# A two-layer graph network on one core: products scaled out of PSUM by VectorE into two running sums, instead of evicted by ScalarE to planes that VectorE sums

### What is the reference?

```python
def _rgcn_layer(x, src, dst, edge_type, w_rel, root, bias):
    seg = dst * NUM_REL + edge_type
    sums = jax.ops.segment_sum(x[src], seg, num_segments=N * NUM_REL)
    cnt = jax.ops.segment_sum(jnp.ones(seg.shape, x.dtype), seg, num_segments=N * NUM_REL)
    mean = (sums / jnp.maximum(cnt, 1.0)[:, None]).reshape(N, NUM_REL, -1)
    return jnp.einsum('nrd,rdo->no', mean, w_rel) + x @ root + bias
...
edge_type = jnp.argmax(msg[:, 16:-16], axis=1)
h = jax.nn.relu(_rgcn_layer(x, src, dst, edge_type, w_rel1, root1, b1))
y = _rgcn_layer(h, src, dst, edge_type, w_rel2, root2, b2)
return _layernorm(x + y, axis=-1)
```

### Which lines change?

ScalarE no longer evicts. For each block VectorE multiplies each of the ten products by its reciprocal count straight out of PSUM and adds it to one of two running sums: products 0, 2, 4, 6, 8 to z_a, the others to z_b. A semaphore orders each operation after the one two before it. z_b begins with the bias; z_a begins with the residual in layer 2. VectorE copies the next transposed block (xt_s), adds the root product to z_a, and adds z_a to z_b. This is done one step later than the eviction was, and ahead of the next block's products. ScalarE keeps the clearing of the ring. The residual now has a single place, `base[:, 2]`, for all blocks; before, the last three blocks had three places.

```diff
         x_in = sb("x_in", [P, PER, C])
         xt_s = sb("xt_s", [P, P])
-        prod = sb("prod", [P, R + 4, C])
+        base = sb("base", [P, 3, C])
+        z_a = sb("z_a", [P, C])
+        z_b = sb("z_b", [P, C])
         z_s = sb("z_s", [P, C])
...
         std = sb("std", [P, 1])
         rstd = sb("rstd", [P, 1])
-        PLANES = [(0, R + 2), (1, R + 4)]
-
-        late = attr[:, :, :, :].rearrange("p k j m -> p (k j m)")
-        late = [late[:, n * (R + 4) * C:(n + 1) * (R + 4) * C].rearrange("p (r c) -> p r c", c=C) for n in range(2)]
-
         ps_agg = [ps(f"ps_agg{q}") for q in range(4)]
...
                 def load_resid(b):
                     n = block_rows(b)
-                    if isinstance(b, int) and b >= NBLOCK - 3:
-                        sp.wait_ge(resid_in, b * 16)
-                        if b == NBLOCK - 1:
-                            sp.wait_ge(red_done, b - 2 + NBLOCK)
-                    else:
-                        sp.wait_ge(red_done, b + NBLOCK)
-                    sp.dma_start(planes_of(b)[0:n, R + 2, :], x[bass.ds(b * P, n), :]).then_inc(resid_in, 16)
+                    sp.wait_ge(red_done, b + NBLOCK)
+                    sp.dma_start(base[0:n, 2, :], x[bass.ds(b * P, n), :]).then_inc(resid_in, 16)
 
...
                         if not (first and k < 2):
                             load_resid(s - 2)
-                        if last and k == PER - 1:
-                            load_resid(NBLOCK - 2)
-                            load_resid(NBLOCK - 1)
                         if not (first and k < 3):
                             save_out(s - 3)
+                load_resid(NBLOCK - 2)
                 save_out(NBLOCK - 3)
+                load_resid(NBLOCK - 1)
                 save_out(NBLOCK - 2)
...
             act.dma_start(wall[1][:, :, :], w_rel2.rearrange("r d o -> d r o")).then_inc(weights_in[1], 16)
             act.dma_start(root[1][:, :], root2[:, :]).then_inc(weights_in[1], 16)
-            for plane, b in ((0, b1), (R + 3, b2)):
-                act.dma_start(prod[:, plane, :], b.rearrange("(u o) -> u o", u=1).to_broadcast([P, C])
+            for plane, b in ((0, b1), (1, b2)):
+                act.dma_start(base[:, plane, :], b.rearrange("(u o) -> u o", u=1).to_broadcast([P, C])
                               ).then_inc(bias_in, 16)
...
                     a_.activation(std[:, :], mv[:, 1:2], ACT.Sqrt, bias=eps[:, 0:1]).then_inc(fin_std, 1)
 
-                def take_block(l, b, at):
-                    bb = b + l * NBLOCK
-                    act.wait_ge(rc_done, bb + 1)
-                    if isinstance(b, int) and b == NBLOCK - 1:
-                        act.wait_ge(red_done, bb - 2)
-                    elif not (isinstance(b, int) and (b >= NBLOCK - 3 or l == 0 and b == 0)):
-                        act.wait_ge(red_done, bb)
-                    to = planes_of(b)
-                    for q in range(3):
-                        act.wait_ge(y_ready, bb * 3 + (q + 1))
-                        for c in range(min(4, R - 4 * q)):
-                            r = 4 * q + c
-                            ins = a_.activation(to[:, 2 + r, :], ps_y[q][:, c * C:(c + 1) * C], ACT.Copy,
-                                                scale=rc_s[:, r:r + 1])
-                        if q == 2:
-                            if not (isinstance(b, int) and b == NBLOCK - 1):
-                                a_.copy(xt_s[:, :], ps_y[2][:, 3 * C:4 * C])
-                            ins = a_.copy(to[:, 1, :], ps_y[2][:, 2 * C:3 * C])
-                        ins.then_inc(y_taken, 1)
+                def clear_block(l, b, at):
+                    act.wait_ge(y_ready, (b + l * NBLOCK) * 3 + 3)
                     a_.copy(ring[:, :, at * P:(at + 1) * P], zero_f[:, 0:1].rearrange("p (a u) -> p a u", a=1)
...
                             next_indices(l, i, 2 * k, last)
                             next_indices(l, i, 2 * k + 1, last)
-                            if l == 0 and last and k == PER - 2:
-                                act.wait_ge(attr_used, NBLOCK)
-                                for there in late:
-                                    for plane in (0, R + 3):
-                                        a_.copy(there[:, plane, :], prod[:, plane, :])
-                            if not (first and k < 3) and not (last and k == PER - 1):
+                            if not (first and k < 3):
                                 finish(l, s - 3)
                             if not (first and k < 2):
-                                take_block(l, s - 2, (k - 2) % PER)
-                    finish(l, NBLOCK - 4)
+                                clear_block(l, s - 2, (k - 2) % PER)
+                    for b in (NBLOCK - 3, NBLOCK - 2, NBLOCK - 1):
+                        finish(l, b)
                     for b in (NBLOCK - 2, NBLOCK - 1):
-                        take_block(l, b, b % PER)
-                        finish(l, b - 1)
-                    finish(l, NBLOCK - 1)
+                        clear_block(l, b, b % PER)
 
...
                     dve.wait_ge(fold_done, n + 1)
 
-                def give_reciprocals(l, b):
+                def scale_and_sum(l, b):
+
                     bb = b + l * NBLOCK
-                    dve.wait_ge(y_taken, bb * 3 + 3)
                     if l == 0:
...
                     dve.sem_inc(held, 1)
                     v_.tensor_copy(rc_s[:, :], rc_all[:, bass.ds(b * R, R)]).then_inc(rc_done, 1)
+                    dve.wait_ge(rc_done, bb + 1)
+                    if l == 1:
+                        dve.wait_ge(resid_in, b * 16 + 16)
+                    for q in range(3):
+                        dve.wait_ge(y_ready, bb * 3 + (q + 1))
+                        for c in range(min(4, R - 4 * q)):
+                            r = 4 * q + c
+                            to = (z_a, z_b)[r % 2]
+                            y = ps_y[q][:, c * C:(c + 1) * C]
+                            if r == 4 or r == 8:
+                                dve.wait_ge(z_step, bb * 8 + (3 if r == 4 else 6))
+                            elif r == 5 or r == 9:
+                                dve.wait_ge(y_taken, bb * 3 + (4 if r == 5 else 5))
+                            elif r >= 2:
+                                dve.wait_ge(z_step, bb * 8 + (r - 1 if r < 4 else r - 2))
+                            if l == 0 and r == 0:
+                                ins = v_.tensor_scalar(to[:, :], y, rc_s[:, r:r + 1], None, ALU.mult)
+                            else:
+                                before = to[:, :] if r > 1 else base[:, 2 if r == 0 else l, :]
+                                ins = v_.scalar_tensor_tensor(out=to[:, :], in0=y, scalar=rc_s[:, r:r + 1], in1=before,
+                                                              op0=ALU.mult, op1=ALU.add)
+                            if q < 2 and c == 3:
+                                ins.then_inc(y_taken, 1)
+                            else:
+                                ins.then_inc(z_step, 1)
+                    if not (isinstance(b, int) and b == NBLOCK - 1):
+                        v_.tensor_copy(xt_s[:, :], ps_y[2][:, 3 * C:4 * C])
+                    dve.wait_ge(z_step, bb * 8 + 7)
+                    v_.tensor_tensor(z_a[:, :], ps_y[2][:, 2 * C:3 * C], z_a[:, :], ALU.add).then_inc(y_taken, 1)
 
...
 
                     bb = b + l * NBLOCK
-                    lo, hi = PLANES[l]
-                    dve.wait_ge(y_taken, bb * 3 + 6)
                     if l == 0:
...
                             dve.wait_ge(relu_done, b)
                     else:
-                        dve.wait_ge(resid_in, b * 16 + 16)
                         if not (isinstance(b, int) and b == 0):
...
                         else:
                             dve.wait_ge(relu_done, NBLOCK)
-                    v_.tensor_reduce(out=z_s[:, :], in_=planes_of(b)[:, lo:hi, :].rearrange("p r o -> p o r"),
-                                     op=ALU.add, axis=AX.X).then_inc(red_done, 1)
+                    dve.wait_ge(z_step, bb * 8 + 8)
+                    dve.wait_ge(y_taken, bb * 3 + 6)
+                    v_.tensor_tensor(z_s[:, :], z_a[:, :], z_b[:, :], ALU.add).then_inc(red_done, 1)
                     if l == 1:
...
                             add_oct(l, i, 2 * k + 1, None, k,
                                     s + 2 if l == 0 and not (last and k >= PER - 2) else None)
-                            if not (first and k < 2):
-                                give_reciprocals(l, s - 2)
                             if not (first and k < 3):
+                                scale_and_sum(l, s - 3)
                                 add_up(l, s - 3)
-                    for b in (NBLOCK - 2, NBLOCK - 1):
-                        if l == 0:
+                    for b in (NBLOCK - 3, NBLOCK - 2, NBLOCK - 1):
+                        if l == 0 and b == NBLOCK - 2:
                             dve.wait_ge(rc_turned, 2)
```

(18 more changed lines are left out.)

### Where does the old version spend its time?

How to read it: one execution, slowest core, us unless ns; L and a number is a source line. 1 busy time by engine, 2 the same in 40 slices (tenths; PEclk the granted TensorE clock), 3 DMA queues, 4 the chain that set the end, 5 groups by cost and what they waited for, 6 DMA issues and landing times.

```text
span 3985.8 us, 55809 instructions
## 1 busy us (share of the span) xinstructions
PE 2110.8 (53%) x12375; PEld 1978.5 (50%) x12376; DVE 2285.4 (57%) x5258; ACT 943.8 (24%) x3137; POOL 2972.2 (75%) x3140
## 2 busy tenths in 40 slices
PE   2655555555555555555545555555555555555555
PEld 2555555555555555555534444444444444444444
DVE  7866666666666666666624444444444444444445
ACT  1222222222222222222312222222222222222223
POOL 7777777777777777777667777777777777777775
PEclk9777777777777777777767777777777777777777
DMA  5322222222222222222122222222222222222221
GB/s 114 81 77 77 76 77 76 77 77 75 76 77 76 76 77 76 77 77 68 50 55 62 63 63 62 63 63 62 63 63 62 63 63 62 63 62 62 63 62 49
DMA packets 206601, 275.40 MB, mean 69 GB/s; under 512 B 62732, under 2 KB 156428, under 8 KB 206444
## 3 DMA queue, kind: packets, MB, share of 16 engines
q0 software_dynamic: 100032, 205.07, 20.5%
q1 hardware_dynamic: 101534, 67.96, 6.0%
q10 hardware_dynamic: 4878, 0.86, 0.2%
HBM read 260.85 MB, written 12.80 MB: 69 GB/s over the span
## 4 chain that ended last, share of the span: by engine, by line
POOL 31%; issue 12%; PE 3%; DVE 2%; ACT 1%; DMA 1%; POOLq 0%; DVEq 0%; ACTq 0%
POOL rows L1314 31%; PE ps_agg L1629 2%; DVE z_s L1923 1%; DMA rows<-table,idx_s 1%; PE ps_agg L1625 1%; ACT prod L1522 1%; PE ps_y L1648 0%; ACT attr L1522 0%; ACT ring L1529 0%; DVE S L1838 0%; POOLq L1336 0%; DVE stats L1927 0%; ACT idx_s L1481 0%; DVE mv L1930 0%; POOLq L1338 0%
## 5 line engine op out<-in xcount | busy, mean ns | idle before, releaser
L1314 POOL DMA_INDIRECT rows<-table,idx_s x1563 | 1478.8, 946 | 502.4 <-issue 472.7
L1314 POOL DMA_INDIRECT rows<-in_x_dram,idx_s x1507 | 1428.3, 948 | 459.5 <-issue 458.6
L1629 PE MATMUL ps_agg<-S,rows 128*128 128x140 f32 x6272 | 1348.9, 382 | 0.0
L1629 PEld LDWEIGHTS ps_agg<-S,rows 128*128 128x128 f32 x6272 | 1321.1, 282 | 31.0
L1887 DVE TENSOR_TENSOR ring<-ps_agg,ring 128x440 f32 x784 | 483.2, 616 | 1066.2 <-PE ps_agg L1629 1022.8
L1625 PE MATMUL ps_agg<-zero_b 128*128 128x440 bf16 x784 | 384.8, 491 | 939.2 <-DMA rows<-table,idx_s 803.3
L1625 PEld LDWEIGHTS ps_agg<-zero_b 128*128 128x128 bf16 x784 | 104.4, 133 | 993.3 <-issue 962.3
L1481 ACT COPY idx_s<-idx_t 128x8 uint32 (+1 forms) x385 | 82.9, 217 | 2120.9 <-PE ps_agg L1629 2120.6
L1858 DVE TENSOR_TENSOR cnt_ring<-ps_agg,cnt_ring 10x14 f32 x1568 | 264.9, 169 | 520.0 <-PE ps_agg L1629 371.9
L1923 DVE TENSOR_REDUCE z_s<-prod 128x128 f32<-128x1536 f32 (+1 forms) x192 | 551.4, 2872 | 1.5 <-ACT h_s L1504 1.4
L1604 PE MATMUL ps_agg<-hit,hit_typ 128*128 128x56 bf16 x392 | 85.5, 218 | 842.4 <-DMA rows<-in_x_dram,idx_s 733.7
(11 more groups left out here) (123 smaller groups left out, 960.9 us busy)
## 6 DMA issues: line engine op xcount, KB each, us to landing
attr<-in_edge_attr_dram SPq DMA_DIRECT2D x97, 336.0 KB, 3.2
rows<-table,idx_s POOLq DMA_INDIRECT x1563
rows<-in_x_dram,idx_s POOLq DMA_INDIRECT x1507
x_in<-in_x_dram SPq DMA_DIRECT2D x97, 64.0 KB, 2.0
table<-h_s SPq DMA_DIRECT2D x97, 64.0 KB
x_in<-table SPq DMA_DIRECT2D x97, 64.0 KB, 1.9
out_dram<-o_s SPq DMA_DIRECT2D x97, 64.0 KB
prod<-in_x_dram SPq DMA_DIRECT2D x95, 64.0 KB
```

The lines of the kernel that those rows point to most:

```text
L1314: pool.indirect_dma_start(out=rows[:, slot, j, :], out_offset=None, in_=(x, htab)[l][:, :], in_offset=bass.IndirectOffsetOnAxis(ap=at, axi ...
L1629: ins = t_.matmul(bank[:, bass.ds(off[j] * R, TCOL)], lhsT=rows[:, o % PER, j, :], rhs=S[:, o % PER, j, :], start=False, stop=(c == 3))
```

### How long did it take before?

| | |
|---|---|
| time, median of 3 | 3979.05 us |
| profiled execution: its own time, its span | 3987.73 us, 3985.8 us |
| busy: POOL, DVE, PE, ACT | 2972.2 (75%), 2285.4 (57%), 2110.8 (53%), 943.8 us (24%) |
| gathers on POOL: number, mean of one | 3126, 0.95 us |
| granted TensorE clock, mean | 0.75 |

### Faster or slower?

About level: a run takes 0.21% more time than it did.

The changed kernel takes 3987.82 us (median of 28 runs, 3984.93 to 3990.43) against 3979.45 us (28 runs, 3977.22 to 3981.93): ratio 1.0021, 95% interval [1.0015, 1.0027]. It is 8.4 us slower, inside the forecast range of 3975 to 3990 us, and nearly three times the +3 us that was forecast.

A forecast was written before the change was run, and what follows sets the result against it. GpSimd's gathers were taken to bound the kernel, with the cost in the two layers' drains: +1 us and +4 us, of which cheaper operations might return 4. It expected +3 us, 3982 us, range 3975 to 3990 us.

The forecast's parts named there:

- GpSimd bounds the steps, and the change lies off its path there.: In the steps, GpSimd's 3126 gathers take about 3,920 us; row buffers seven octs deep keep the other engines' changes off the path.
- A block takes 3.7 us of VectorE.: Per block in the drains: ten scalings at 0.25 us, 2.5 us, plus copies and two dependent adds, about 1.2 us.
- The last blocks of layer 2 take 23.4 us in place of 19.2 us, with three uncovered loads of about 1.2 us.: Layer 2's drain: blocks 14.8 us, norms and statistics 5.0, uncovered residual loads 3.6; sum 23.4 us, +4 us.
- The last blocks of layer 1 take 17.0 us in place of 16.1 us.: Layer 1's drain: four blocks at 3.7 us, counts 1.6, ReLU 0.6; sum 17.0 us, +1 us.
- Cheaper scalings would give back 4 of the 5 us, so +3 us.: Both drains: operations of 0.20 us would give back 4 of the 5 us; +3 us was expected.
- What the change costs begins with the last add to the ring.: Both drains: the prediction counted from the last blocks' reduction, 16.1 and 19.2 us before, with no term for an earlier start.
- The slower side: waits on semaphores make a scaling 0.40 us.: In the drains, eighty scalings of 0.40 us add 12 us, giving about 3996 us; chance of slower 0.14.

### Why was the prediction right on the place and the sign, and small on the size?

The main cause of the measured loss is the ends of the two layers. In the two profiles the wait of GpSimd between the layers grew by 1.6 us (26.0 to 27.6 us) and the stretch from the last gather to the end of the span by 4.4 us (26.6 to 31.0 us): 6.0 of the 8.4 us. The largest part of it is shown by undoing it: with places of their own for the residuals of the last three blocks, the time fell by 3.55 us. With the change kept in the first 92 blocks of each layer, and the last six done the old way, the kernel took 3980.80 us, which cannot be told from the 3979.45 us of before (ratio 1.0004, interval 0.9994 to 1.0013). But in that run the wait between the layers is 1.1 us shorter than in the kernel before. So by medians and single profiles some 2.4 us lie outside the two ends (8.4 less 6.0, or 1.35 and 1.1), and their cause stays open.

Each row of the table undoes more of the change than the one above it; a difference as small as 0.39 us is not clear of noise.

| what was done to the changed kernel | time, us | less than the row above by | last gather of layer 1 to first of layer 2, us | last gather to end of span, us |
|---|---|---|---|---|
| nothing | 3987.82 | | 27.6 | 31.0 |
| residuals of the last three blocks in places of their own, loaded early | 3984.27 | 3.55 | 27.0 | 27.5 |
| last four blocks of each layer evicted by ScalarE as before | 3983.88 | 0.39 | 27.2 | 26.7 |
| last six blocks of each layer evicted as before | 3980.80 | 3.08 | 24.9 | 26.4 |
| the kernel before | 3979.45 | 1.35 | 26.0 | 26.6 |

Point by point:

- *GpSimd bounds the steps, and the change lies off its path there.* This held to within the 2.4 us that lie outside the ends: in the changed kernel GpSimd waits 945.7 us between gathers for nothing that the profile shows, 948.1 us in the kernel before. VectorE's scalings of 3.6 us a block, in place of a reduction of 2.8 or 3.05 us, and 572.1 us of idle time of TensorE in front of its products cost no more than that in all the steps.
- *A block takes 3.7 us of VectorE.* It took 3.61 us. A scaling was priced at 0.25 us, and one starts every 0.26 us. The Trainium skill ("VectorE: DVE Perf Modes", the section on the TRN2 errata) gives 120 cycles and, without a faster perf mode, one an element at 0.96 GHz for an operation out of PSUM, an estimate of 0.26 us for 128 columns. The trace agrees for the scalings.
- *The last blocks of layer 2 take 23.4 us in place of 19.2 us, with three uncovered loads of about 1.2 us.* Measured: 23.4 us, and waits of 1.16, 1.22 and 1.18 us. Giving these residuals places of their own gave 3.55 us back. This is the largest single part, and the prediction had its cause and its size.
- *The last blocks of layer 1 take 17.0 us in place of 16.1 us.* They took 16.6 us.
- *Cheaper scalings would give back 4 of the 5 us, so +3 us.* This is a step that failed: the sum was +5 us, and it was cut for operations of 0.20 us that no row showed. One scaling starts 0.26 us after another, so nothing was given back: counted as the sum counts them, the last blocks took 0.5 and 4.2 us more, 4.7 us. Nor does +3 us follow, as giving back 4 of 5 us leaves +1 us; it is a value between the two sums.
- *What the change costs begins with the last add to the ring.* This is the other step that failed: the term was left out. VectorE holds TensorE from the step before. TensorE may make a block's products only when VectorE has scaled those of the block before, so in the last steps of a layer it waits, and aggregates the last gathers later. In the kernel before, the last add to the ring of layer 1 ended 8.2 us after the last gather:

```profile
1977.15 0.95 POOL L1314 DMA_INDIRECT rows<-in_x_dram,idx_s  x1 [0.30 <-issue]
...
1985.68 0.62 DVE L1887 TENSOR_TENSOR ring<-ps_agg,ring 128x440 f32 x1
```

  In the changed kernel it ended 9.3 us after it (1975.80 to 1985.12), and 8.9 us in the run that moved only the residuals: the term is some 1 us in layer 1. Doing two more blocks the old way at the ends of the layers took the wait between them from 27.2 to 24.9 us and 3.08 us off the time. In that run TensorE aggregated the first of the last four octs at a granted clock of 1.00, in 1.11 us, where the kernel before had 0.50 and took 2.08 us: by about that 1 us its wait between the layers is shorter than before the change.
- *The slower side: waits on semaphores make a scaling 0.40 us.* With two running sums they did not. With one, in layer 1, ten took 3.83 us, one starting 0.39 us after another (3.83 less 0.34, over nine): the second sum is what hides the wait.

How TensorE's waiting shows, in windows of the changed kernel (after the window and its length: busy us and instructions of PE, PEld, DVE, ACT and POOL, then the granted clock, the DMA share and GB/s), and in the timeline's row of the first eight products:

```profile
1948.60:1951.80 3.20, 0.00 (x0) 0.01 (x1) 2.63 (x11) 0.13 (x1) 2.54 (x3) 0.50 0.25 63
1951.80:1955.40 3.60, 3.58 (x17) 3.60 (x18) 3.47 (x12) 0.31 (x1) 2.69 (x4) 0.50 0.19 48
```

```profile
1951.82 3.75 PE L1613 MATMUL ps_y<-wall,ring 128*128 128x128 f32 x16 [3.31 <-DVE z_b L1892]
```

and of the kernel before, the window and the row of the same products:

```profile
1949.60:1952.00 2.40, 2.40 (x24) 2.40 (x23) 2.18 (x9) 0.20 (x1) 1.89 (x2) 1.00 0.21 55
```

```profile
1949.60 1.95 PE L1648 MATMUL ps_y<-wall,ring 128*128 128x128 f32 x16
```

In the first window TensorE waits for VectorE, and the granted clock there is 0.50, 1.2 GHz. In the second, in which it makes the products, it is still 0.50, and the sixteen instructions of the first eight take 3.75 us. In the kernel before they follow the aggregation at once, at 1.00 (2.4 GHz), in 1.95 us. So the wait is paid once as idle time and again in slower products.

That the measured time lies inside the forecast range of 3975 to 3990 us owes something to the width of the range, as two terms were off the same way. The chance of a time within 0.2% of before was put at 0.82, of a slower one at 0.14; the measured 0.21%, with an interval from 0.15 to 0.27%, lies on the border between the two.

What stays open is the 2.4 us outside the ends. The traces point to layer 1. In profiles with the same pace of gathers (1.248 us), layer 1 took 1963.6 to 1964.7 us from its first gather to its last in the four kernels with the change in its steps and two sums, and 1962.9 and 1958.9 us in two that evict in every step, while layer 2 took 1951.4 to 1952.4 us and 1952.0 and 1951.5 us. Gathers of 0.97 us and more number 59 to 66 in layer 1 of those four, and 24 to 53 in the three kernels that evict in every step. But the kernels that evict differ among themselves by as much, so no cause is shown. More code for VectorE in the kernel before (3978.50 us) and its transfers issued closer together (3978.17 us) did not raise its median, and taking away VectorE's one addition of two SBUF tiles in layer 1 (3980.23 us) gave no clear answer.

### What carries over to other kernels?

An engine with time to spare in every step still sets how long the pipeline takes to drain: count the last blocks one by one, from the last item of the engine that bounds, and not from the first operation that the change touches. A buffer that the change makes single may cost nothing in steps of 20 us and a wait for its load in each block of the drain (1.2 us here); a second place for the last blocks gives it back. And where a sum of rows and a hope differ, forecast the sum.

### What did the runs show of the hardware?

- An operation of VectorE that waits by a semaphore on the one just before it started 0.39 us after it (scalings of 128 columns out of PSUM, one running sum). Where it waits on the one two before it (two sums), the operations start 0.26 us apart.
- Some gathers on GpSimd are longer where they overlap certain operations of VectorE. In the changed kernel 22 of the 172 that overlap the addition of z_a and z_b, two tiles in SBUF, took 0.97 us or more, and 62 of the 2692 others (counted in the timeline from 100 to 1950 and from 2110 to 3840 us). One of them:

```profile
2472.99 0.29 DVE L1916 TENSOR_TENSOR z_s<-z_a,z_b 128x128 f32<-128x128 f32 x1
2473.04 1.06 POOL L1308 DMA_INDIRECT rows<-table,idx_s  x1 [0.30 <-issue]
```

  The Trainium skill ("GPSIMD Engine Reference", Specifications) has GpSimd share its SBUF interfaces with VectorE, with contention where an instruction of VectorE has two SBUF inputs. The counts agree with it; a run without that addition in layer 1 did not settle it (42 longer gathers in place of 59 there, but 29 in place of 6 in layer 2, whose code was the same).
- TensorE, idle for 3.3 us in front of a block's products, made them at a granted clock of 0.50, and they took 3.75 us in place of 1.95 us.
